# Expert weights prepared in the drain of the attention stage, first norms in groups, last residuals on VectorE

### What does this kernel compute?

```
x = x + gat(layernorm(x), adj, W, a)                 # 4 heads of 32, softmax over neighbours
x = x + moe(layernorm(x), Wg, bg, W1, b1, W2, b2)    # top 2 of 8 experts, hidden width 512

gat:  h = x @ W ; e = leaky_relu(s1[n] + s2[m], 0.2) ; e = -inf where adj == 0 ; softmax(e) @ h
moe:  g = x @ Wg.T + bg ; two best, softmax of the two
      y_e = relu(x @ W1[e].T + b1[e]) @ W2[e].T + b2[e] ; out = sum of p_e * y_e
```

### What does the change do?

- The host lays W1 out as d, e, h; W2 as p, e, c, d; b1 as p, e, c. TensorE's 64 transposes of weights are gone, and the loads are contiguous in each partition.
- The preparation leaves the prologue. W1 is loaded into `G[:, 1]` behind the loads of x; W2 into `G[:, 0]` once the last attention sum is done. The largest value of W1 and b1 is taken by VectorE at the end of slot 15, the scales in slots 16 to 18, the copies of W1 by ScalarE in slot 17 and by VectorE in slot 18, the largest value of W2 at the head of slot 19, its scales in the middle of the table, ScalarE's copies ahead of its pads, VectorE's behind `tab_ready`. Each copy is now 4 pieces of 1,024 columns.
- The first norms have buffers for all 64 tiles and are taken in nine groups: batches 0 and 1 alone, then pairs. Group 0 comes ahead of everything on VectorE, groups 1 and 2 in slot -1, groups 3 to 8 in slots 0 to 5; from slot 6 there is no `stats1`, and GpSimd has no `rstd1`.
- For batches 14 and 15, `add` and `low_rows` run on VectorE and not on GpSimd.
- The first four tiles of x are loaded ahead of the constants; the eight small loads of `a` are issued by ACT. `h32` gets a buffer of its own.

```diff
+GROUPS = [(0, 1), (1, 1)] + [(b, 2) for b in range(2, NB, 2)]
+TAIL = NB - 2
+PIECES = 4
...
         def _(sp):
+            sp.dma_start(xr[:, 0:NT, :], xd[:, 0:NT, :]).then_inc(S["ld_x0"], 16)
             sp.dma_start(cst[:, :], const).then_inc(S["ld_const"], 16)
...
+            sp.dma_start(xr[:, NT:4 * NT, :], xd[:, NT:4 * NT, :]).then_inc(S["ld_x1"], 16)
             load_adj(Batch(0))
+            sp.dma_start(xr[:, 4 * NT:TILES, :], xd[:, 4 * NT:TILES, :]).then_inc(S["ld_x2"], 16)
             load_adj(Batch(1))
-            sp.dma_start(xr[:, XSPLIT:TILES, :], xd[:, XSPLIT:TILES, :]).then_inc(S["ld_x1"], 16)
+            sp.dma_start(b1r[:, :], b1.rearrange("p e c -> p (e c)")).then_inc(S["ld_w1"], 16)
+            sp.dma_start(W1r, W1.rearrange("d e h -> d (e h)")).then_inc(S["ld_w1"], 16)
...
+            sp.wait_ge(S["o_ready"], NB * NT)
+            sp.dma_start(W2r, W2.rearrange("p e c d -> p (e c d)")).then_inc(S["ld_w2"], 16)
             pad_rows(sp, range(E // 2))
...
         def _(act):
+            def high_weights(raw, split, scale, step):
+                act.wait_ge(S["scale_steps"], step)
+                w = E * HID // PIECES
+                for k in range(PIECES):
+                    act.activation(split[:, 0, k * w:(k + 1) * w], raw[:, k * w:(k + 1) * w], ACT.Copy,
+                                   scale=scale).then_inc(S["w_act"], 1)
...
                 if m2:
                     normalised2(m2)
+                if at.s == NB + 1:
+                    high_weights(W1r, W1f, sc[:, 3:4], SCALE1)
             slots(act, body, 1, 4)
+            high_weights(W2r, W2f, sc[:, 7:8], SCALE2)
...
+            def low_weights(raw, split, scale, done):
+                w = E * HID // PIECES
+                for p in range(PIECES):
+                    dve.wait_ge(S["w_act"], done + p + 1)
+                    dve.scalar_tensor_tensor(split[:, 1, p * w:(p + 1) * w], raw[:, p * w:(p + 1) * w], scale,
+                                             split[:, 0, p * w:(p + 1) * w], ALU.mult, ALU.subtract) \
+                       .then_inc(S["w_dve"], 1)
...
+                if tail(R):
+                    c.wait()
+                    xh = xr[:, R.n * NT + 2 * half:R.n * NT + 2 * half + 2, :]
+                    dve.tensor_tensor(xh, xh, att[:, ts, :], ALU.add).then_inc(S["x1_ready"], 1)
+
+            def low_rows(Q):
+                dve.wait_ge(S["hi_ready"], Q.n + 1)
+                dve.tensor_tensor(rowt[:, Q.p, :, D // 2:D].bitcast(FP16), xn2[:, :, :],
+                                  rowt[:, Q.p, :, 0:D // 2].bitcast(FP16), ALU.subtract).then_inc(S["lo_ready"], 1)
...
+                if at.s == NB + 2:
+                    scales1()
+                if at.s == NB + 3:
+                    dve.wait_ge(S["ld_w2"], 16)
+                    largest_weights(W2r, 1)
...
+                if at.s == -1:
+                    group_stats(1)
+                    shift1(0)
+                    group_stats(2)
...
-                if p2:
-                    stats1(p2, [0, 1])
+                if at.s is not None and 0 <= at.s and at.s + 3 < len(GROUPS):
+                    group_stats(at.s + 3)
...
+                if at.s == NB - 1:
+                    dve.wait_ge(S["ld_w1"], 32)
+                    largest_weights(W1r, 0)
+                    largest_weights(b1r[:, :], 2)
+                if at.s == NB:
+                    top_rows((0, 2), 1, 0)
+                if at.s == NB + 2:
+                    low_weights(W1r, W1f, sc[:, 3:4], 0)
```

More of the change, by code:

```diff
@@ L114, in hold, with tail @@
     eng.sem_inc(turns, 1)
+def tail(B):
+    return isinstance(B.n, int) and B.n >= TAIL
 class Chain:
@@ L139 @@
 EDGE = 0x8181
+GROUPS = [(0, 1), (1, 1)] + [(b, 2) for b in range(2, NB, 2)]
+LN1_DONE = [2 * NT * sum(n for _, n in GROUPS[:g + 1]) for g in range(len(GROUPS))]
+TAIL = NB - 2
+SCALE1, SCALE2 = 12, 17
+PIECES = 4
 LN_STEPS, S_STEPS, MX_STEPS, ARG_STEPS, X_STEPS, ATT_STEPS, ROUTE_STEPS, PLACE_STEPS = 8, 5, 2, 6, 2, 4, 13, 10
@@ L233, in build @@
         sc = sb("sc", [P, 16])
+        top = sb("top", [P, 4])
         Gw = G[:, 0].rearrange("p h t n -> p (h t n)").bitcast(U16) \
@@ L464, in body @@
                     scatter(m4, 0)
-                if p2:
-                    rstd1(p2)
-                if m3:
+                if at.s is not None and at.s + 3 < len(GROUPS):
+                    rstd1(at.s + 3)
+                if m3 and not tail(m3):
                     low_rows(m3)
@@ L472, in body @@
                     scatter(m4, 1)
-                if m1:
+                if m1 and not tail(m1):
                     add(m1, 0)
@@ L485, in _ @@
             pool.dma_start(bgb[:, :], bg.partition_broadcast(P)).then_inc(S["small_ready"], 16)
-            slots(pool, body, 2, 4)
+            for g in range(3):
+                rstd1(g)
+            slots(pool, body, 0, 4)
             def send(B):
@@ L638, in _, with stats, group_stats @@
         def _(dve):
+            def stats(c, src, bs, mv, js):
+                for j in js:
+                    c.did(dve.bn_stats(bs[:, j, :], src[:, j, :]))
+                hold(dve, c.sem, c.now(), S["dve_turns"])
+                for j in js:
+                    c.did(dve.bn_aggr(mv[:, j, :], bs[:, j, :]))
+            def group_stats(g):
+                b, n = GROUPS[g]
+                dve.wait_ge(S["ld_x0" if b == 0 else "ld_x1" if b < 4 else "ld_x2"], 16)
+                for l in range(b, b + n):
+                    c = Chain(dve, S["ln1"], LN_STEPS, l)
+                    stats(c, xr, bs1, mv1, range(l * NT, (l + 1) * NT))
+            group_stats(0)
             dve.wait_ge(S["ld_const"], 16)
@@ L708, in stats, with largest_weights @@
-            def stats(c, src, bs, mv, js):
-                for j in js:
-                    c.did(dve.bn_stats(bs[:, j, :], src[:, j, :]))
-                hold(dve, c.sem, c.now(), S["dve_turns"])
-                for j in js:
-                    c.did(dve.bn_aggr(mv[:, j, :], bs[:, j, :]))
+            k = Chain(dve, S["scale_steps"], 0, 0)
+            def largest_weights(W, q):
+                dve.tensor_reduce(sc[:, q:q + 1], W, AX.X, ALU.max, apply_absolute_value=True).then_inc(S["w_max"], 1)
@@ new lines, in top_rows, with exponent @@
+            def top_rows(columns, rows, first):
+                dve.wait_ge(S["w_rows"], rows)
+                for r, q in enumerate(columns):
+                    dve.tensor_reduce(top[0:1, q:q + 1], bank[5][0:1, r * P:(r + 1) * P], AX.X, ALU.max) \
+                       .then_inc(S["w_top"], 1)
+            def exponent(q):
+                k.did(dve.tensor_scalar(sc[:, 4 + q:5 + q].bitcast(I32), sc[:, q:q + 1].bitcast(I32), 0x7F800000,
+                                        None, ALU.bitwise_and))
@@ L946, in body @@
                     route(m4, 9)
-                if p1:
-                    shift1(p1)
+                if at.s == -1:
+                    group_stats(1)
+                    shift1(0)
+                    group_stats(2)
+                if at.s == 0:
+                    shift1(1)
+                    shift1(2)
+                if at.s is not None and 0 < at.s <= len(GROUPS) - 3:
+                    shift1(at.s + 2)
                 if p0:
@@ L989, in body @@
                     route(m3, 0)
-                if p2:
-                    stats1(p2, [2, 3])
                 if m3:
@@ L1001, in body @@
                     route(m3, 3)
+                    if tail(m3):
+                        low_rows(m3)
                 if m2:
@@ L1038, in _ @@
                 cur += 1
+            scales2()
             ends = cnt[:, cur, :].unsqueeze(1).to_broadcast([P, TAB, E])
```

239 lines of the change are left out of this document (121 added, 118 removed).

### What does the profiler show before the change?

The page is one execution under the profiler, slowest core; times in us unless marked ns, Lnnn a source line. Parts: engine busy times, 40 slices in busy tenths (PEclk is TensorE's granted clock), DMA queues, the critical chain, the costliest instruction groups (busy, mean ns, idle before and its releaser), DMA issues.

```text
span 702.1 us, 23589 instructions
## 1 busy us (share of the span) xinstructions
PE 505.2 (72%) x7510; PEld 461.2 (66%) x7570; DVE 546.9 (78%) x1573; ACT 450.1 (64%) x916; POOL 448.9 (64%) x404
## 2 busy tenths in 40 slices
PE   0457998788777888788884208999999999996000
PEld 0345987687777887778783106888888888885000
DVE  2756899988999999999987524878888888785465
ACT  0348798686767676576662106888888888883343
POOL 0012454888787888888888770877878787777100
PEclk9975999988988878888987557999999999999555
DMA  7911121322211222212001152333333333330687
GB/s 245 382 38 61 63 63 63 92 82 92 84 49 69 86 79 83 66 47 87 31 29 39 40 116 55 94 84 90 90 87 86 90 86 93 84 89 25 212 254 252
DMA packets 62059, 67.67 MB, mean 96 GB/s; under 512 B 7122, under 2 KB 45693, under 8 KB 61968
## 3 DMA queue, kind: packets, MB, share of 16 engines
q1 hardware_dynamic: 43616, 44.31, 21.2%
q0 software_dynamic: 8816, 17.46, 7.8%
q10 hardware_dynamic: 9536, 4.73, 2.4%
HBM read 44.16 MB, written 23.22 MB: 96 GB/s over the span
## 4 chain that ended last, share of the span: by engine, by line
issue 33%; DVE 25%; POOL 19%; DMA 9%; ACT 5%; PE 4%; DVEq 2%; SPq 1%; POOLq 1%; another core or an unknown queue 0%; ACTq 0%
POOL expert_out L492 12%; POOL expert_rows L444 5%; DMA adji<-expert_out 3%; DVE bs L710 3%; DVE rowt L926 3%; ACT G L517 2%; DVE G L733 2%; DMA out<-adji 2%; DMA G<-in_L_ffn_W 2%; DMA expert_rows<-rowt,idx 2%; DVE mv L713 1%; DVE T L742 1%; DVE s L801 1%; ACT xn L522 1%; PE bank L1150 1%
## 5 line engine op out<-in xcount | busy, mean ns | idle before, releaser
L492 POOL DMA_INDIRECT expert_out<-ysb,bidx x142 | 170.5, 1200 | 61.5 <-issue 43.1
L444 POOL DMA_INDIRECT expert_rows<-rowt,idx x128 | 145.3, 1135 | 45.3 <-issue 31.9
L517 ACT ACTIVATE G<-bank,s2c 128x512 uint8<-128x512 f32 x256 | 154.5, 700 | 21.4 <-remote 21.4
L1150 PE MATMUL bank<-V,G 128*128 128x66 bf16 x3072 | 135.5, 201 | 31.8 <-ACT G L517 28.2
L609 ACT ACTIVATE G<-bank,b1s,sc 128x256 f32<-128x256 f32 x284 | 137.2, 563 | 12.8 <-PE bank L1310 12.8
L1150 PEld LDWEIGHTS bank<-V,G 128*128 128x128 fp8e4 x3072 | 126.0, 102 | 9.6 <-issue 3.2
L1320 PE MATMUL bank<-W2h,G 128*128 x1704 | 106.5, 219 | 2.8 <-DVE ysb L1075 1.3
L1320 PEld LDWEIGHTS bank<-W2h,G 128*128 128x128 f16 x1704 | 96.5, 97 | 18.1 <-issue 17.8
L1310 PE MATMUL bank<-xt,W1h 128*128 128x256 f16 x852 | 106.9, 276 | 0.0
L1060 DVE TENSOR_TENSOR G<-G 128x1024 f16<-128x1024 f32 x71 | 87.0, 1225 | 2.4
L1310 PEld LDWEIGHTS bank<-xt,W1h 128*128 x852 | 81.5, 99 | 9.1
(11 more groups left out here) (158 smaller groups left out, 867.9 us busy)
## 6 DMA issues: line engine op xcount, KB each, us to landing
adji<-in_adj SPq DMA_DIRECT2D x16, 1024.0 KB, 5.8
xb<-expert_rows SPq DMA_DIRECT2D x71, 130.0 KB
adji<-expert_out SPq DMA_DIRECT2D x16, 512.0 KB, 4.5
out<-adji ACTq DMA_DIRECT2D x16, 256.0 KB, 3.1
expert_out<-ysb,bidx POOLq DMA_INDIRECT x142
G<-in_L_ffn_W SPq DMA_DIRECT2D x1, 2048.0 KB, 14.3
expert_rows<-rowt,idx POOLq DMA_INDIRECT x128, 2.4
xr<-in_x SPq DMA_DIRECT2D x1, 768.0 KB, 10.6
```

Of the source, the lines that this page charges most:

```text
L444: pool.indirect_dma_start(xs, bass.IndirectOffsetOnAxis(ap=idx[:, Z.p, k, j:j + 1], axis=0), rowt[:, Z.p, j, :], None).then_inc(scattered[ ...
L492: pool.indirect_dma_start(ybuf, bass.IndirectOffsetOnAxis(ap=bidx[:, B.o, t:t + 1], axis=0), ysb[:, B.q, t, :], None, bounds_check=2 * TOK ...
L517: act.activation(Gs[:, M.p, h // 2, mt, :, h % 2], zb[h][:, :], ACT.Sign, bias=s2c[:, M.p, mt, h:h + 1]).then_inc(S["z_used"], 1)
L1150: last = mm(o[:, h, :], G8[:, R.p, h // 2, mt, nt * P:(nt + 1) * P, h % 2], v[:, h, :], start=False, stop=(part == H and mt == NT - 1 and ...
```

### How long did it take before?

| | us |
|---|---|
| runs shown: median (lowest to highest) | 709.22 (705.26 to 709.45) |
| the profiled execution | 703.93 |
| its span, first to last instruction | 702.1 |
| outside the span | 1.8 |
| busy: PE, DVE, ACT, POOL | 505.2, 546.9, 450.1, 448.9 |
| the expert stage, from the first block's load to the last send | 422 to 652 |
| the last stage | 652 to 702 |

### What was expected?

Taken as bounds: weights ahead of batch 0, VectorE and GpSimd holding each other in the middle slots, GpSimd's scatters in the drain. 703.93 - 32.1 + 5 - 20.7 + 9.8 = 665.9, plus 2: 668 us; range 650 to 685.

### Faster or slower?

The kernel now needs 5.0% less time.

The kernel after takes 673.43 us (median of 4 runs, 670.35 to 675.15), against 708.72 of the kernel before in the same job: a ratio of 0.950 (95% interval 0.947 to 0.953). The profiled execution took 675.15 us, its span is 673.3, the longest of the four. The forecast was 668, the range 650 to 685.

The account below looks back on a forecast made before the run.

Parts of the forecast that it names:

- Prologue, -32.1: Prologue: without the weights' work, scores of batch 0 come at 20.8 us against 53.02, 32.1 us sooner (29 to 35).
- Slots 0 to 5, +5: First slots: statistics of two batches each and a wider group ahead of edge mask 0 cost 5 us (2 to 8).
- Slots 6 to 15, -20.7: Middle slots: without `stats1`, `shift1` and `rstd1`, ten intervals fall from 20.9 to 18.8 us each, saving 20.7 us.
- GpSimd becomes the bound: Middle slots: VectorE could do a slot in 16.4 us, GpSimd in 18.4, so GpSimd sets the pace.
- the rival that the holding stays: Middle slots: GpSimd's `low_part` still holds VectorE's small copies; 15.6 us saved instead of 20.7, 673 us; chance 0.22.
- The rival of TensorE: Middle slots: TensorE holds the slot at 20.5 us, saving 3.7 us in all; 685 us; chance 0.07.
- Drain, +9.8: Drain: weights' work delays batch 15's target rows, and pads behind W2's copies delay the first expert block's load by 9.8 us.
- one of the prediction's own signs of being wrong: Drain: the prediction would be wrong if the pads land ahead of the scatters.

Follow-up runs that it names:

- e3: The host's layout of W1, W2 and b1 alone, on the kernel before: 702.2 us, ratio 0.996.
- e10: Kernel after with batch 0's shift ahead of batch 1's statistics, and x's next part and the first adjacency held until the small loads are in: 673.7 us.
- e8: e7 with the first norms in groups of one batch instead of two: 673.1 us, ratio 0.956.
- the mean of the five: Mean over profiles of the kernel after, e2, e4, e7 and e10, whose middle slots are the same: 196.5 us from edge mask 5 to 15.
- e1: Kernel after with VectorE taking the places and indices ahead of the values in each slot: 669.1 us, ratio 0.950.
- e2: Kernel after with the adds and low rows of the last two batches back on GpSimd: 671.6 us, ratio 0.954.
- e9: e7 with three buffers instead of two for the scattered rows and their target rows: 668.8 us, ratio 0.942.
- e5: e1 with the adds and low rows of all batches on VectorE: 659.1 us, ratio 0.936.
- e12: Kernel after with the adds and low rows of all batches on VectorE: 664.0 us, ratio 0.937.
- e4: Kernel after with the weights' largest values, scales and W1's low parts elsewhere in the drain, ScalarE's pads ahead of its copies: 664.0 us, ratio 0.944.
- e7: Kernel after with all attention slots written out, no loop; a control: 672.7 us, ratio 0.954.

### Why was the prediction right, and where not?

- **Prologue, -32.1: right in sum by luck, two steps wrong.** The small loads were 1.8 us later than taken, and the table load, which I had put on the path for 1.28 us, ran at 4.85 us, during the wait. The steps from the small loads to the shift took 3.2 us and not 3.6, and the misses cancel. By the Trainium skill's 1380 ns of drain ("ScalarE: Activation LUTs", What ACT_TABLE_LOAD costs) behind it another 1.4 us would have been due. This trace can't show it, since ScalarE waits until 13.60 us in any case; in the trace before, where the load ends at 30.80 us, the next activation starts at 30.82, and nothing of it shows. e3 confirms that the move and not the layout made the gain, e10 that the bulk loads held the small ones back.
- **Slots 0 to 5, +5: within its bounds** (+1.0 ahead of edge mask 0 and +6.0 behind it, +4.5 by the mean of the five). In e8 the ones in the slots are gone (79.7 us against 81.0 before).
- **Slots 6 to 15, -20.7: the term that was mis-sized, by a wrong step.** It was -9.3 in this profile and -12 as the mean of five with the same slots, 19.7 us a slot and not 18.8. The step that failed is "GpSimd becomes the bound". Its own slot was well read, 18.0 us in e1. But VectorE was put at 16.4 us from the last slots, in which its copy was short, and with the holding left its slot is longer than GpSimd's: in half of after's slots it works 19.7 us and waits for no other engine, while GpSimd waits for it. That is the rival that the holding stays, which had a chance of 0.22. A slot of this kind took 21.1 to 22.1 us before, so that it fell by about VectorE's own 1.95, as this rival has it. Its sum of 15.6 is that of e2 (208.7 - 193.1), the highest of the five, and its 673 us is the time measured. That the forecast's range held is thus no proof of its mechanism: the rival lay inside it.

  In the other half of the slots VectorE waits for 1.2 to 4.1 us. Taking the hold off copy and CAST (e1) brings slots of 17.7 to 18.3 us, near the forecast's 18.4 for GpSimd; but in the second half every other slot has VectorE waiting 3 to 4 us and takes 20 to 21, so that the kernel gains 0.5% at most. e9 adds to the holding and pays for it. VectorE's own slot is 16.5 to 17.3 us (e5's 18.04 less the 1.54 added there; e1's slow slot less its waits), 0.7 to 0.9 of it on a held edge mask.

  The rival of TensorE isn't borne out: VectorE waits for no product in the slots of 19.7 us. What shortens the slot is relief of GpSimd by 3.1 us: 9 us (e12), by less holding of VectorE; after that VectorE is the bound with no wait left (e5, e12). Why VectorE waits for TensorE's scores in one slot and not in the next stays open.
- **Drain, +9.8: +6.1, one step wrong.** Target rows of batch 15 +14.1 against +14.7, with the waits at the places named and e2 showing that GpSimd's relief was spent on them. Wrong was the end: ScalarE's pads did not wait for its copies, which is one of the prediction's own signs of being wrong. They were issued from 383.55 to 387.84 while W2's copies ran to 386.9, at their median of 4.1 us were in by 392 at the latest, and the scatter released the load, at 389.79 + 2.87. The forecast had put 9.8 us there by the pads and would have had 4.5 by the scatter (425.5 against 421.0). It was 6.1, because the last scatter landed 13.6 us behind the start of the target rows' CAST and not 11.2: GpSimd, idle since 378.05, began 1.07 us behind it, the eight scatters stood 9.7 us from first to last and not 8.8, and the landing took 2.87 and not 2.3.
- **Slips of addition.** 8.5 + 1.8 + 1.6 is 11.9 and not 12.1, VectorE's list in the drain adds up to 19.3 and not 19.5, and 431.3 - 421.83 is 9.5 and not 9.8. None changes a reading.
- **The sum.** -32.2 + 7.0 - 9.3 + 6.1 - 0.5 = -28.9 of the span, forecast -38. The misses, +11.4 in the middle slots, +2.0 in the first, -3.7 in the drain and -0.5 behind it, make 9 us of the span; at the medians 5.4 are left, since before's profiled execution lay below its median and after's above.

### What carries over to other kernels?

Find each engine's slot from one in which it waits for nothing, and count its held instructions in as long as nothing of the change removes the holding: VectorE 19.7 us here and not the 16.4 of the last slots, GpSimd 18.0. Where two engines that feed each other are that close, take work off the one that holds the other: 3.1 us off GpSimd for 1.5 on VectorE gave 1.3%, while another order of VectorE's instructions, which took 1.1 us a slot off its busy time, gave 0.5% at most. And work moved into a drain is free only where the engine waits: the weights' steps cost 6 us where they stood ahead of the target rows and nothing once most of them stood elsewhere (e4).

### What did the runs show of the hardware that I had not expected?

- ScalarE's queue issued four DMAs from 383.55 us on while activations ahead of them in its stream ran until 386.9.
- Eight loads of 0.1 KB, the last issued at 4.82 us, were in at 10.28 with 768 KB of x and the first adjacency, 1 MB, issued meanwhile, and at 6.78 with these held back (e10).
- GpSimd's power took 1.04 us for 128x4 and 1.64 us for 128x8 numbers.
- Taking away a wait can lengthen the instructions themselves: in e9 VectorE was busy for 191.7 us with the same 623 instructions that took 171.1 in e7, and GpSimd's 128x256 add took 1.14 us in the mean in place of 0.73.
- With a third of the attention's products left out, the granted clock in the stretch was 0.78, the lowest of all runs (0.85 to 0.95 in the others), and TensorE was busy nearly as long, 159.2 us against e2's 162.5.
